# Routing each token through its two chosen experts: sorted rows, indirect transfers and per-tile expert weights

**Profiler page.** How to read it: one execution, slowest core, us unless ns; L and a number is a source line. 1 busy time by engine, 2 the same in 40 slices (tenths; PEclk the granted TensorE clock), 3 DMA queues, 4 the chain that set the end, 5 groups by cost and what they waited for, 6 DMA issues and landing times.

```text
span 2849.6 us, 25916 instructions
## 1 busy us (share of the span) xinstructions
PE 2498.0 (88%) x8180; PEld 1510.3 (53%) x8180; DVE 1770.3 (62%) x2758; ACT 1453.9 (51%) x1938; POOL 1093.9 (38%) x841
## 2 busy tenths in 40 slices
PE   2899999999999997677898898898898897998977
PEld 1456555565656564223555465465564564565665
DVE  2544444444444423789968869869779679678630
ACT  0222322323222222554686786786776776867733
POOL 0220101202010100455655565565565556557622
PEclk6899999999999998788999999999999999999989
DMA  7000000000000000344464564564554554546622
GB/s 250 0 0 1 23 23 0 23 1 23 1 23 6 3 8 30 104 117 116 134 173 126 136 178 113 140 171 111 148 159 124 164 146 125 162 140 164 173 76 82
DMA packets 278665, 263.33 MB, mean 92 GB/s; under 512 B 15136, under 2 KB 209456, under 8 KB 278528
## 3 DMA queue, kind: packets, MB, share of 16 engines
q1 hardware_dynamic: 278528, 261.67, 32.9%
HBM read 252.61 MB, written 9.01 MB: 92 GB/s over the span
## 4 chain that ended last, share of the span: by engine, by line
PE 18%; DVE 12%; issue 10%; ACT 8%; DMA 7%; POOL 4%; SPq 1%; DVEq 0%; ACTq 0%; POOLq 0%
DMA w_stage<-h_T 6%; PE bank L1271 5%; PE bank L193 4%; DVE w_st L1204 3%; DVE bank L1196 3%; PE bank L199 3%; PE bank L200 3%; POOL d_in L1186 2%; ACT w_ring L1427 2%; ACT bank L1251 2%; DVE cv L1024 2%; ACT L1251 2%; PE bank L1504 1%; POOL f1L L1373 1%; PE bank L1505 1%
## 5 line engine op out<-in xcount | busy, mean ns | idle before, releaser
L1186 POOL TENSOR_TENSOR d_in<-u,bc 128x512 f32<-128x512 f32 x512 | 665.3, 1315 | 444.6 <-DMA bc<-bc_rows 318.8
L1196 DVE TENSOR_TENSOR_SCAN bank<-bank,d_in 128x512 f32<-128x512 f32 x512 | 624.7, 1221 | 188.0 <-ACT bank L1251 159.7
L1271 PE MATMUL bank<-w_st,ident 128*128 128x512 f32 x1024 | 542.6, 643 | 118.7 <-DVE w_st L1204 118.4
L1251 ACT ACTIVATE bank<-dt,a_neg 128x512 f32<-128x512 f32 x512 | 348.1, 687 | 300.0 <-DVE w_st L1204 298.5
L199 PE MATMUL bank<-f1H,w_ring 128*128 128x512 f32 x768 | 355.5, 463 | 39.4 <-POOL f1L L1373 26.4
L1271 PEld LDWEIGHTS bank<-w_st,ident 128*128 128x128 f32 x1024 | 194.3, 201 | 351.3 <-DVE w_st L1204 222.8
L1204 DVE TENSOR_TENSOR w_st<-bank,bc 128x512 f32<-128x512 f32 x512 | 344.1, 673 | 55.1 <-PE bank L1271 54.9
L200 PE MATMUL bank<-f1L,w_ring 128*128 128x512 f32 x768 | 312.6, 407 | 0.0
L748 DVE SCALAR_TENSOR_TENSOR f_both<-bank,rt,f_both 128x256 f32<-128x256 f32 x256 | 112.1, 480 | 303.9 <-PE bank L193 303.9
L176 POOL TENSOR_TENSOR norm_rstd<-norm_veps,minus_half 128x4 f32<-128x4 f32 x24 | 24.3, 1011 | 613.3 <-DVE norm_veps L172 613.3
L199 PE MATMUL bank<-f0H,w_ring 128*128 128x512 f32 x512 | 227.9, 445 | 10.8 <-POOL f0L L1373 5.6
(11 more groups left out here) (175 smaller groups left out, 3573.6 us busy)
## 6 DMA issues: line engine op xcount, KB each, us to landing
bc<-bc_rows SPq DMA_DIRECT2D x256, 512.0 KB, 5.1
w_stage<-h_T SPq DMA_DIRECT2D x256, 256.0 KB, 3.4
w_stage<-w_T SPq DMA_DIRECT2D x128, 128.0 KB, 3.2
xA<-L_attn_x SPq DMA_DIRECT2D x8, 512.0 KB, 4.0
x_mid<-xA SPq DMA_DIRECT2D x8, 512.0 KB, 2.9
xB<-x_mid SPq DMA_DIRECT2D x8, 512.0 KB, 5.0
xM<-x_mid SPq DMA_DIRECT2D x8, 512.0 KB, 8.0
x_out<-xM SPq DMA_DIRECT2D x8, 512.0 KB, 6.6
```

Of the source, the lines that this page charges most:

```text
L1186: pool.tensor_tensor(d_in[:, nth(b, s) % IN, :], u[:, c, :], rows_tile(b, use)[:, 0, :], ALU.mult).then_inc(in_made.sem, 1)
L1196: dve.tensor_tensor_scan(bank[:, :], bank[:, :], d_in[:, nth(b, s) % IN, :], 0.0, ALU.mult, ALU.add).then_inc(scanned.sem, 1)
L1251: act.activation(state_bank(b, s)[:, :], dt[:, c, :], ACT.Exp, scale=a_neg[:, c, n:n + 1]).then_inc(dA_made.sem, 1)
L1271: pe.matmul(y_bank(c)[:, :], ident[:, :], w_st[:, nth(b, s) % WG, :], start=False, stop=(n == NST - 1)).then_inc(summed.sem, 1)
```

**Old kernel.**

| what | value |
|---|---|
| time, median of 3 runs | 2847.69 us (2846.69 to 2848.17) |
| time of the profiled execution | 2851.47 us |
| its span | 2849.6 us |
| mean granted TensorE clock | 0.941 |
| TensorE busy | 2498.0 us, 88% |
| VectorE busy | 1770.3 us, 62% |
| ScalarE busy | 1453.9 us, 51% |
| GpSimd busy | 1093.9 us, 38% |
| moved by DMA | 263.33 MB, mean 92 GB/s |

**Computes.**

```python
shared_out = silu(xf @ sw1) * (xf @ sw3) @ sw2
s = sigmoid(xf @ router_w.T)
_, topk_idx = top_k(s + router_bias, 2)
s_sel = take_along_axis(s, topk_idx, axis=1)
denom = s_sel.sum(axis=1, keepdims=True)
gates = where(denom > 1e-09, s_sel / (denom + 1e-09), 1 / 2)
comb = einsum('nke,nk->ne', one_hot(topk_idx, 8), gates)
h = gelu(einsum('nd,edh->neh', xf, ew1), approximate=False)   # ew1: 8 x 256 x 256
y = einsum('neh,ehd->ned', h, ew2)                            # ew2: 8 x 256 x 256
routed_out = einsum('ned,ne->nd', y, comb)
out = shared_out + routed_out
```

**Patch.** For each batch the kernel now counts the tokens of each expert with small products (`rank`), gives each of the 1024 token-expert pairs a slot in a list that is sorted by expert and padded to tiles of 128 rows, and works out which expert each of the at most 15 tiles belongs to. GpSimd scatters the normalized rows to `xs_rows` in HBM with 8 indirect transfers. SyncE loads them back by tiles, and for each tile reads the expert's number into a register and fetches that expert's up and down weights (256 KB each) to a ring of 6 places. TensorE turns each tile, VectorE applies the modulation, and up, Gelu and down follow for pairs of tiles. ScalarE copies the results to `eo`, SyncE stores them to `eo_rows`, and GpSimd gathers them with 8 more indirect transfers. VectorE then adds the two rows of each token, each times its gate. The dense experts and their resident weights are gone, the planned places of the first stage are new numbers (`PLAN_A`), the ring of feed-forward banks is taken in program order, and `w_in` is loaded at the start of the second stage.

```diff
+PLAN_A = dict(
+    turn=68.2, x_in=36, stats1=27.1, norm1=21.7, stats2=14, norm2=11.2, q_mul=7.1, q_add=9.2, sim=15.3, sim_max=15,
+    sim_exp=16.5, gated=23, wo=26.4, wo_add=26.2, f_stats=36, f_rstd=38, f_norm=40, f_turn=38, fT=38.1, router=40,
+    r_sig=41, route=41.3, shared=37.1, s1_act=32.1, s_mul=41.6, rank=44, slots=43.5, s2=50, s2_out=50.6, scatter=45,
+    xs_in=5, w_list=5, w_first=7.5, w_second=-1.6, xsT=0.3, e_act=1.2, eo_out=9.9, gather=3, combine=8, x_out=10,
...
+
+    NTILE = TOP * S // P + E - 1
+    NPAIR = (NTILE + 1) // 2
+    CHUNK = 4
+    NCHUNK = (NTILE + CHUNK - 1) // CHUNK
...
+    xs_rows = [scratch(f"xs_rows{i}", (NTILE * P, D)) for i in range(2)]
+    eo_rows = [scratch(f"eo_rows{i}", (NTILE * P, D)) for i in range(2)]
...
-            w_down = sb("w_down", [P, E, KR, D])
+            WE, EO = 6, 3
+            w_exp = sb("w_exp", [P, WE, KD + KR, D])
...
-                for e in range(E):
-                    sp.dma_start(w_up[:, e, :, :], k_tiles(ins["L0_ffn_ew1"][e])).then_inc(expert_weights_in.sem, 16)
-                    sp.dma_start(w_down[:, e, :, :], k_tiles(ins["L0_ffn_ew2"][e])).then_inc(expert_weights_in.sem, 16)
+
+                sp.wait_ge(consts_made.sem, 3)
+                for i in range(2):
+                    rows_of_tiles = xs_rows[i].rearrange("(t p) d -> p t d", p=P)
+                    for t in range(0, NTILE, 2 * CHUNK):
+                        n = min(2 * CHUNK, NTILE - t)
+                        sp.dma_start(rows_of_tiles[:, t:t + n, :], xs[:, 0:n, :]).then_inc(zeros_in.sem, 16)
...
+            def expert_at(b, i):
+
+                return x1_at(b + 1) + PLAN_A["experts"][i]
...
+            def rows_sync(b):
+                tiles = xs_rows[b % 2].rearrange("(t p) d -> p t d", p=P)
+                for c in range(NCHUNK):
+                    yield expert_at(b, 2 * c) - PLAN_A["xs_in"]
+                    if c == 0:
+                        sp.wait_ge(*scattered.all(b))
+                        if b:
+                            sp.wait_ge(*x2_made.all(b - 1))
+                    if c >= 2:
+                        sp.wait_ge(*xs_turned.at(b, 2 * c - 2))
+                    n = min(CHUNK, NTILE - CHUNK * c)
+                    o = c % 2 * CHUNK
+                    sp.dma_start(xs[:, o:o + n, :], tiles[:, CHUNK * c:CHUNK * c + n, :]).then_inc(xs_in.sem(NCHUNK * b + c), 16)
+                out_tiles = eo_rows[b % 2].rearrange("(t p) d -> p t d", p=P)
+                for i in range(NPAIR):
+                    yield expert_at(b, i + 2) + PLAN_A["eo_out"]
+                    sp.wait_ge(*eo_made.at(b, i + 1))
+                    n = len(tiles_of(i))
+                    sp.dma_start(out_tiles[:, 2 * i:2 * i + n, :], eo[:, (NPAIR * b + i) % EO, 0:n, :]
+                                 ).then_inc(eo_stored.sem(NPAIR * b + i), 16)
+
+            def weights_sync(b):
+                yield expert_at(b, 0) - PLAN_A["w_list"]
+                sp.wait_ge(*r_step.at(b, R_EXPERT))
+                _, experts = nc.values_load_multi_w_load_instructions(
+                    expert_of[b % 2][0:1, :], engines=[mybir.EngineType.SP], min_val=0, max_val=E - 1,
+                    skip_runtime_bounds_check_because="a count of experts, held to E - 1 by a minimum")
+                for w in range(NTILE):
+                    yield expert_at(b, w // 2) - PLAN_A["w_first"] + 0.1 * (w % 2)
+                    use = NTILE * b + w
+                    if use >= WE:
+                        before, old = divmod(use - WE, NTILE)
+                        sp.wait_ge(*e_up_done.at(before, old // 2 + 1))
+                    of_expert = ins["L0_ffn_ew1"][bass.ds(experts[w], 1), :, :].rearrange("e (k p) n -> p (e k) n", p=P)
+                    sp.dma_start(w_exp[:, use % WE, 0:KD, :], of_expert).then_inc(w_exp_in.sem(use), 16)
+
+                    yield expert_at(b, w // 2) - PLAN_A["w_second"] + 0.1 * (w % 2)
+                    if use >= WE:
+                        sp.wait_ge(*e_down_done.at(before, old // 2 + 1))
+                    of_expert = ins["L0_ffn_ew2"][bass.ds(experts[w], 1), :, :].rearrange("e (k p) n -> p (e k) n", p=P)
+                    sp.dma_start(w_exp[:, use % WE, KD:, :], of_expert).then_inc(w_exp_in.sem(use), 16)
+
             def ffn_pool(b):
-                yield x1_at(b) + 38
+                yield x1_at(b) + PLAN_A["f_rstd"]
                 norm_rstd(norm3, b)
+                for j in range(TOP * TT):
+                    yield x1_at(b) + PLAN_A["scatter"] + 0.6 * j
+                    if j == 0:
+                        pool.wait_ge(*r_step.at(b, R_SLOT))
+                        pool.wait_ge(*norm3.step.all(b))
+                        if b < 2:
+                            pool.wait_ge(zeros_in.sem, 4 * 16)
+                        else:
+                            pool.wait_ge(*xs_turned.all(b - 2))
+                    slot = bass.IndirectOffsetOnAxis(slots[b % 2][:, j:j + 1], 0)
+                    pool.indirect_dma_start(xs_rows[b % 2], slot, xhatF[:, j % TT, :], None).then_inc(scattered.sem(b), 16)
+                for j in range(TOP * TT):
+                    yield expert_at(b, NPAIR + 1) + PLAN_A["gather"] + 0.6 * j
+                    if j == 0:
+                        pool.wait_ge(*xs_turned.all(b))
+                        for last in range(NPAIR - EO, NPAIR):
+                            pool.wait_ge(*eo_stored.all(NPAIR * b + last))
+                    slot = bass.IndirectOffsetOnAxis(slots[b % 2][:, j:j + 1], 0)
+                    pool.indirect_dma_start(xs[:, j, :], None, eo_rows[b % 2], slot).then_inc(gathered.sem, 16)
 
...
+                yield x1 + PLAN_A["slots"]
+                bank = ffn.bank["rank", b]
+                rank, total = bank[:, 0:TT * E], bank[:, TT * E:(TT + 1) * E]
+                count, end, begin = (shares[:, j, :] for j in range(3))
+                dve.wait_ge(*r_done.all(b))
+                dve.tensor_tensor(over[:, 0:E, :], total[:, :, None].broadcast_to([P, E, E]),
+                                  tile_edge[:, None, :].broadcast_to([P, E, E]), ALU.is_gt).then_inc(r_step.sem, 1)
+                dve.wait_ge(*r_step.at(b, 15))
+                dve.tensor_reduce(count, over[:, 0:E, :], AX.X, ALU.add).then_inc(r_step.sem, 1)
+                dve.wait_ge(*r_step.at(b, 16))
+                dve.tensor_tensor_scan(end, ones[:, 0:E], count, 0.0, ALU.mult, ALU.add).then_inc(r_step.sem, 1)
+                dve.wait_ge(*r_step.at(b, 17))
+                dve.tensor_tensor(begin, end, count, ALU.subtract).then_inc(r_step.sem, 1)
+                dve.wait_ge(*r_step.at(b, 18))
+                dve.tensor_tensor(over[:, :, :], shares[:, 1:2, :].broadcast_to([P, NTILE, E]),
+                                  iota_t[:, :, None].broadcast_to([P, NTILE, E]), ALU.is_le).then_inc(r_step.sem, 1)
+                dve.wait_ge(*r_step.at(b, 19))
+                dve.tensor_reduce(expert_f[:, :], over[:, :, :], AX.X, ALU.add).then_inc(r_step.sem, 1)
+                dve.wait_ge(*r_step.at(b, 20))
+                if b >= 2:
+                    dve.wait_ge(*w_exp_in.all(NTILE * (b - 1) - 1))
+                dve.tensor_scalar(expert_of[b % 2][:, :], expert_f[:, :], E - 1.0, None, ALU.min).then_inc(r_step.sem, 1)
+                dve.wait_ge(*r_step.at(b, 21))
+
+                dve.scalar_tensor_tensor(out=place, in0=shares[:, 2:3, :].broadcast_to([P, TT, E]), scalar=float(P),
+                                         in1=rank.rearrange("p (t e) -> p t e", t=TT), op0=ALU.mult, op1=ALU.add).then_inc(r_step.sem, 1)
+                dve.wait_ge(*r_step.at(b, 22))
+                dve.tensor_tensor(work, chosen, r[:, 6:7, :, :].broadcast_to([P, TOP, TT, E]), ALU.mult).then_inc(r_step.sem, 1)
+                dve.wait_ge(*r_step.at(b, 23))
+                dve.tensor_reduce(slot_f[:, :, :], work, AX.X, ALU.add).then_inc(r_step.sem, 1)
+                dve.wait_ge(*r_step.at(b, 24))
+                if b >= 2:
+                    dve.wait_ge(*gathered.all(b - 2))
+                dve.tensor_copy(slots[b % 2][:, :], slot_f[:, :, :].rearrange("p j t -> p (j t)")).then_inc(r_step.sem, 1)
...
-                        bank = ffn_bank(b, down_tile[e] + n)
-                        yield expert_at(b, e) + 3 + n
-                        if e == 0:
-                            dve.wait_ge(*s2_out.at(b, n + 1))
-                            dve.wait_ge(*r_step.all(b))
-                        else:
-                            dve.wait_ge(*e_sum.at(b, 2 * (e - 1) + n + 1))
-                        dve.wait_ge(*down_done.at(b, 2 * e + n + 1))
-                        for j in range(2):
-                            t = 2 * n + j
-                            i = dve.scalar_tensor_tensor(out=f[:, t, :], in0=bank[:, j * D:(j + 1) * D], scalar=r[:, 7, t, e:e + 1],
...
+            def experts_vector(b):
+                x, f = xA[b % 3], f_tok[b % 2]
+                for i in range(NPAIR):
```

(138 more changed lines are left out.)

274 lines of the change are left out of this document (118 added, 156 removed).

**Estimate beforehand.** TensorE was taken to pace the first stage's batches: 32 us less work minus 7 us of waits, over seven periods 175 us, less about 20 at the end, so 2848 - 155 = 2693 us; predicted 2695, range 2630 to 2780.

**Outcome.** Change in run time: -4.2%.

| what | before | after |
|---|---|---|
| time, median | 2847.19 us (2845.11 to 2848.17, 4 runs) | 2726.73 us (2725.0 to 2727.7, 4 runs) |
| ratio of after to before | | 0.9577, 95% interval 0.9561 to 0.9594 |
| span of the profiled execution | 2849.6 us | 2724.6 us |
| mean granted TensorE clock | 0.941 | 0.927 |
| TensorE busy | 2498.0 us, 88% | 2330.2 us, 86% |

What follows compares the result with a forecast made beforehand.

Steps and rivals of the forecast that it cites:

- Cost of the new tiles: TensorE, first stage: 15 tiles a batch cost 25 us in place of 57.5 us of dense experts, 32 us less.
- The pace of the old kernel: First stage before the change: stores of x_mid from 289.1 to 1107.9 us, so 117.0 us a batch over seven periods.
- the other outcome that the prediction priced: First stage: 16 indirect transfers and the awaited gather hold batches to 125 us; 64 us more, 2910 us; slower had 0.09.
- The weight load as the limit of small products: TensorE, up products of 128 columns: each limited by its weight load, 0.190 us, so 60 make 11.4 us a batch.
- New waits: TensorE, first stage: fixed engine order and a longer routing chain add an estimated 7 us a batch, leaving 25 gained.
- Transfers: First stage: 7.9 MB of tile weights a batch, 29 us at 270 GB/s, and some 6 MB of rows fit a shorter period.
- VectorE's load: First stage: VectorE loses 14.0 us of sums and gets about as much in routing, copies and combining.
- Number of batches and the end: First stage: seven periods gain 25 us each, 175 us; the last batch's exposed chain gives back about 20.

**Why the prediction held, and which of its steps missed.**

**The main cause.** The kernel became 120 us faster because TensorE, which sets the pace of the first stage, does its expert work in 35.9 us a batch instead of 57.4. With only five of eight dense experts and no routing, so with 35.7 us of expert work a batch, the old kernel took 2684 us, 163 to 166 less than with all eight; the changed kernel, with nearly the same expert work on TensorE and all of the routing, took 2727. In six full batches the kernel with five experts was 120.4 us shorter than the old one, and TensorE's busy time was 120.6 us less. So TensorE's time gives some 165 us and routing takes some 43 of it back. That the first stage is bound by TensorE, and that less expert work there shortens it, was forecast and shown.

**Cost of the new tiles: mis-sized.** The prediction put 25 us of TensorE a batch in place of 57.5, and so 32 us less. Measured are 35.9 and 21.5 less. It took the old products from the trace by records (128 down, 64 up) and counted the new ones from the program (60 up, 30 down). But a float32 product, transposes apart, leaves two records: over six batches the trace of the changed kernel has 720 up records, 120 a batch, and 360 down, 60 a batch. Up products cost 14.7 us (forecast 11.4), down products 14.1 (6.8), transposes 4.6 (5.7), ranks 2.45 (1.2).

**The pace of the old kernel: misread.** The prediction divided the time from the first store to the last by seven, which gives 117.0 us a batch. But the seventh period is much shorter than the six before it, as no attention of a next batch lies in it. The additions into `xA` just ahead of the first and the last two stores show it in the old kernel:

```profile
287.83 1.23 DVE L755 TENSOR_TENSOR xA<-xA,f_both 128x1024 f32<-128x1024 f32 x1
...
1051.55 1.23 DVE L755 TENSOR_TENSOR xA<-xA,f_both 128x1024 f32<-128x1024 f32 x1
...
1106.64 1.22 DVE L755 TENSOR_TENSOR xA<-xA,f_both 128x1024 f32<-128x1024 f32 x1
```

Six periods take (1051.55 - 287.83) / 6 = 127.3 us each, the last 55.1. The forecast sum doesn't use the 117.0, but the other outcome that the prediction priced does: batches held to 125 us would not have been 8 us longer than the old kernel's full ones, but 2 us shorter.

**The weight load as the limit of small products: wrong, and it hid part of the miss.** The prediction gave each product of 128 columns the 0.190 us of one weight load. The 720 up records took 88.2 / 720 = 0.1225 us each, below the 0.192 us that the trace gives one load; 240 loads together were busy 28.2 us, 0.1175 each. This is their group in the changed kernel between 400 and 600 us (count, then busy us and mean ns of one):

```profile
L223 PEld LDWEIGHTS bank<-e_buf,w_exp 128*128 128x128 f32 x240 | 28.2, 192 | 0.1
```

Loads overlap each other and the products, as the start and length of 16 loads and of the 16 product records that use them show:

```profile
862.78 1.86 PEld L223 LDWEIGHTS bank<-e_buf,w_exp 128*128 128x128 f32 x16
862.89 1.95 PE L223 MATMUL bank<-e_buf,w_exp 128*128 128x128 f32 x16
```

In the Trainium skill, the page "TensorE: Matmul & The Clock Gate", section "Step-by-step: what each phase is for", says that the next tile's weights load while the present tile's product runs; the trace agrees, with these 1.86 and 1.95 us side by side. With the right count and the wrong rate the new tiles would have come to 120 x 0.190 + 60 x 0.225 + 30 x 0.190 + 16 x 0.156 = 44.5 us: the count was 19 us too low, and the rate made up for 9 of them.

**New waits: too high.** The prediction took 7 us a batch. Against the old kernel TensorE idles 4.0 us a batch more, nearly all of it ahead of a shared product whose input VectorE makes late, behind its wait for the ranks; against the old kernel with five experts a full batch takes (654.70 - 641.75) / 6 = 2.2 us more, with 4.0 us more idle and 1.8 less busy. This stall is not one removable wait. With VectorE's first two shared products moved ahead of that wait the kernel took 2728 us, and TensorE stood 4.1 us a little later, at half clock afterwards. With the combining of the previous batch moved away as well it took 2721 us, and TensorE stood 2.4 us for the norm, which waited for GpSimd behind its scatters. Removing the first wait was expected to give 42 us. It gave nothing in the full batches (109.2 us each) and 8.1 us at the two ends of the first stage, which the kernel's time doesn't show.

**Transfers: right.** The prediction held that 7.9 MB of weights a batch fit a shorter period. With the weights loaded once, the six batches moved 74 instead of 143 GB/s and the kernel took 2725 us, the same. In the full batches no wait of TensorE ends on a weight transfer; behind the start of the last batch two do, 3.1 us in all, and with the weights loaded once that stretch was 5.9 us shorter. VectorE's load came out as forecast, 56.5 us a batch in place of 58.5 (338.80 / 6 and 350.89 / 6).

**Indirect transfers that hold each batch to 125 us, the strongest way to a slower kernel: did not happen.** A full batch took 109.1 us. Sixteen of them to a batch keep GpSimd busy 15.9 us ((49.0 + 46.1) / 6, over the six full batches), and in the full batches of the changed kernel no wait of TensorE ends on them; their latency shows behind the last batch.

**Number of batches and the end: the count was off, the price was right.** The prediction gave seven batches the gain and took back 20 us at the end. All eight gain, since the experts of the last two batches both lie behind the start of batch 7: with five dense experts that stretch fell from 187.5 to 146.2 us. Routing then gives back 167.8 - 146.2 = 21.6 us there. The end looks like this in the changed kernel's timelines (GpSimd, VectorE, TensorE):

```profile
969.14 0.99 POOL L758 DMA_INDIRECT xs<-eo_rows,slots  x1 [46.26 <-DMA eo_rows<-eo]
...
977.95 0.95 POOL L758 DMA_INDIRECT xs<-eo_rows,slots  x1 [0.30 <-issue]
```

```profile
980.69 3.26 DVE L891 SCALAR_TENSOR_TENSOR f_both<-xs,gates,f_both 128x256 f32<-128x256 f32 x8 [21.24 <-DMA xs<-eo_rows,slots]
```

```profile
963.29 2.75 PE L223 MATMUL bank<-w_exp,e_buf 128*128 128x256 f32 x12
998.43 1.97 PE L218 MATMUL bank<-ident,cv 128*128 128x128 f32 x8 [32.39 <-DVE cv L198]
```

TensorE ends its last products at 966.0 us; the last tile is stored, eight gathers run from 969.1 to 978.9, VectorE stands 21.24 us until they have landed and combines from 980.7 on, and `x_mid` is stored at 986.5. TensorE stands 32.39 us here, where it stood 15.46 in the old kernel. In other batches this chain lies beside the next batch's work.

**The sum.** Forecast: 7 x (32 - 7) - 20 = 155 us. Measured, against the old kernel: 163 to 166 for the TensorE time of all eight batches, less 5.5 up to batch 1, 13.0 over six batches and 21.6 at the end (spans of the traces), which leaves 123 to 126; the medians differ by 120, the spans by 125. The gain per batch was forecast 10.5 us too large, or 73 over seven batches; the waits 3 to 5 us too high, or 21 to 34; and one batch's gain of 21.5 us was left out. The 5.5 us up to batch 1 had no term. So the sum came within 35 us of the measured time in part by luck: errors of opposite sign made up for more than half of the largest one.

**The clock.** In the changed kernel TensorE was granted 0.51 of full speed (the lower of the two levels, 1.2 and 2.4 GHz) for 3.4 us from 475.4 us on, after it had worked 1.95 of the 5.4 us before; eight products of 512 columns (16 records) took 8.75 us there, and 7.11 at clock 1.00 when VectorE's first two shared products were moved ahead and no wait stood before them. So this wait of 3.46 us cost another 1.64 in slower products. The Trainium skill, page "TensorE: Matmul & The Clock Gate", section "What's actually happening", puts it so: "the default state is throttled, and activity releases the throttle". The trace agrees, with the 0.51 after the wait and the 1.00 from 478.8 us on. Over the router's products, at 458.0 us, the clock stood at 0.53 although TensorE was busy 3.28 of 3.30 us.

**What to carry to other kernels.**

When a change replaces instructions, count old and new in the same unit, records or program calls, and price each shape at its busy time over count in a dense stretch, not at the mean of one. Where routing work is added to an engine with a fixed order, ask what stands behind it in that queue: cutting one wait out of several parallel chains moves the wait and returns little. The work of a pipeline's last stage has nothing to hide behind, so price its chain by itself.

**What the runs showed of the hardware that was not expected.**

- Loads of 128 x 128 float32 weights follow each other at 0.1175 us (240 in 28.2 us busy), though one is recorded with 0.192 us; products of 128 columns run at 0.1225 us, where 256 columns take 84.7 / 360 = 0.235.
- One indirect transfer of 128 rows of 1 KB kept GpSimd 0.96 us for a gather and 1.02 us for a scatter, and the next one began 0.30 us after its end.
- The second stage, whose code is the same but for the load of `w_in`, took between 1737.3 and 1752.3 us in these traces (2683.7 - 946.4 and 2730.7 - 978.4), so that a difference of a few microseconds in the first stage is lost in it.
